# A gated cross-attention block: the line of deviations turned earlier, key scaling shared with GpSimd, the value's gating moved to ScalarE and GpSimd

**Profile.** One profiled execution on the slowest core, in us unless ns is written; L12 is line 12 of the kernel. 1 busy time (PEld: TensorE's weight loads), 2 busy tenths in 40 slices (PEclk: granted clock), 3 DMA queues, 4 the chain that ended last, 5 costly groups with the idle time before them and its releaser, 6 DMA issues.

```text
span 325.4 us, 6158 instructions
## 1 busy us (share of the span) xinstructions
PE 282.7 (87%) x1845; PEld 241.5 (74%) x1845; DVE 239.3 (74%) x657; ACT 202.1 (62%) x533; POOL 113.9 (35%) x280
## 2 busy tenths in 40 slices
PE   7293988898999798989898996999799998999883
PEld 7182876788778687878787875878587888887783
DVE  0747586979797888888797948788697968685552
ACT  3131354758686768686867765486866868585753
POOL 1132032343525161616161531516153442322340
PEclk9788799999999999999999995999999999999999
DMA  6850958374656748292919285292928080300001
GB/s 170 270 149 10 299 167 250 99 220 131 201 166 140 227 96 271 80 288 55 295 39 297 55 211 151 68 296 54 269 54 239 3 235 9 125 16 3 17 2 32
DMA packets 50753, 46.85 MB, mean 144 GB/s; under 512 B 3872, under 2 KB 48544, under 8 KB 50720
## 3 DMA queue, kind: packets, MB, share of 16 engines
q1 hardware_dynamic: 49872, 45.60, 49.4%
q10 hardware_dynamic: 848, 0.86, 1.0%
HBM read 44.11 MB, written 2.34 MB: 143 GB/s over the span
## 4 chain that ended last, share of the span: by engine, by line
issue 23%; PE 21%; DMA 17%; DVE 14%; ACT 8%; POOL 8%; POOLq 0%; DVEq 0%; ACTq 0%
DMA rstd_rows<-rstd_line 14%; PE s_ps L552 9%; PE n_ps L602 6%; POOL r L489 4%; DVE keys_t L1063 4%; DMA rstd_line<-rstd_t 3%; DVE stats L1013 3%; DVE tops L1075 2%; ACT probs L856 2%; PE n_ps L626 1%; PE n_ps L609 1%; PE n_ps L659 1%; PE s_ps L528 1%; PE s_ps L677 1%; ACT gate_log L896 1%
## 5 line engine op out<-in xcount | busy, mean ns | idle before, releaser
L602 PE MATMUL n_ps<-raw,probs 128*128 128x130 f32 x780 | 118.1, 280 | 16.6 <-DVE o L1122 16.6
L602 PEld LDWEIGHTS n_ps<-raw,probs 128*128 128x128 f32 x780 | 108.0, 192 | 30.5 <-DVE o L1122 19.9
L552 PE MATMUL s_ps<-q,keys_t 128*128 128x256 f32 x416 | 113.4, 388 | 5.8 <-DVE joined L1087 5.3
L856 ACT ACTIVATE probs<-s_ps,log_rstd 128x256 f32<-128x256 f32 x208 | 79.1, 498 | 9.6 <-PE s_ps L575 9.6
L552 PEld LDWEIGHTS s_ps<-q,keys_t 128*128 128x128 f32 x416 | 70.7, 194 | 12.3 <-issue 6.2
L489 POOL TENSOR_TENSOR r<-ve,minus_half 128x2 f32<-128x2 f32 x32 | 22.7, 710 | 102.5 <-DVE ve L1148 102.5
L1087 DVE TENSOR_TENSOR joined<-joined,s_ps 128x256 f32<-128x256 f32 x80 | 33.7, 421 | 13.9 <-PE s_ps L552 7.5
L1013 DVE BATCH_NORM_STATS2 stats<-raw 128x6 f32<-128x256 f32 x112 | 42.6, 416 | 0.0
L1063 DVE TENSOR_TENSOR keys_t<-ct,rstd_rows 128x1664 f32<-128x1664 f32 x15 | 28.4, 1892 | 18.8 <-DMA rstd_rows<-rstd_line 18.8
L1075 DVE TENSOR_TENSOR tops<-tops,s_ps 128x512 f32<-128x512 f32 x48 | 32.8, 682 | 10.1 <-PE s_ps L552 6.3
L864 ACT ACTIVATE y<-x,shift,r 128x128 f32<-128x128 f32 x32 | 14.0, 486 | 14.0 <-DVE shift L1179 14.0
(11 more groups left out here) (119 smaller groups left out, 427.3 us busy)
## 6 DMA issues: line engine op xcount, KB each, us to landing
raw<-in_ctx SPq DMA_DIRECT2D x15, 832.0 KB, 10.1
ct<-in_ctx_t SPq DMA_DIRECT2D x15, 832.0 KB, 8.0
rstd_rows<-rstd_line SPq DMA_DIRECT2D x15, 832.0 KB, 6.2
xt<-in_x_t SPq DMA_DIRECT2D x16, 128.0 KB, 7.7
out_x<-result SPq DMA_DIRECT2D x16, 128.0 KB, 1.9
xq<-in_x SPq DMA_DIRECT2D x15, 128.0 KB, 9.6
raw<-in_ctx SPq DMA_DIRECT2D x1, 448.0 KB, 6.6
raw<-in_ctx SPq DMA_DIRECT2D x1, 384.0 KB, 3.7
```

The lines of the kernel that those rows point to most:

```text
L552: nc.tensor.matmul(scores_at(i), keys_t[p][:, i * P:(i + 1) * P], q[p][:, :], start=begins, stop=True, skip_group_check=True).then_inc(sco ...
L602: last = nc.tensor.matmul(u_at(c, t), probs[c.parity][0:r, i, t * P:(t + 1) * P], raw[c.ring][0:r, i, :], start=n == 0, stop=n == KT - 1, ...
L856: nc.scalar.activation(probs[p][:, i, :], scores_at(i), ACT.Exp, bias=log_rstd[p][:, i:i + 1]).then_inc(exp_done, 1)
```

**Timings so far.**

- time, median of 3: 327.21 us (326.46 to 330.82)
- profiled execution: 327.24 us, span 325.4 us
- TensorE (PE) busy: 282.7 us, 87%
- VectorE (DVE) busy: 239.3 us, 74%
- ScalarE (ACT) busy: 202.1 us, 62%
- GpSimd (POOL) busy: 113.9 us, 35%
- chain that ended last: issue 23%, PE 21%, DMA 17%, DVE 14%, ACT 8%, POOL 8%
- largest line of that chain: DMA rstd_rows<-rstd_line, 14%
- mean granted TensorE clock: 0.969 of full

**Computes.**

```python
def _layernorm(x, w, b): ...            # over the last axis, eps 1e-5
q = _layernorm(layernorm(x), ln1_w, ln1_b)
k = _layernorm(ctx, ln2_w, ln2_b)
v = _layernorm(ctx, ln3_w, ln3_b)
probs = softmax(einsum('bqd,bkd->bqk', q, k) / inv_scale_factor)
out = _layernorm(einsum('bqk,bkd->bqd', probs, v), ln4_w, ln4_b)
x = x + tanh(g_xattn) * out
y = layernorm(x);  y_prev = y shifted by one row, zeros first
xr = mu_r * y + (1 - mu_r) * y_prev;  xk = mu_k * y + (1 - mu_k) * y_prev
r = sigmoid(xr @ W_r.T);  k = xk @ W_k.T
x = x + tanh(g_ffn) * (r * (square(relu(k)) @ W_v.T))
```

**Modification.** The line of the batch after next is turned after centre_o, where VectorE waits for GpSimd's root of the fourth norm, and no longer at the end of the iteration; its read is issued ahead of the store. VectorE scales key tiles 0 to 7, GpSimd tiles 8 to 12, with a semaphore of its own. ScalarE copies the value out of PSUM, times the gate's tanh, into a new tile, and GpSimd multiplies it by the gate (the last batch keeps VectorE's one instruction). At the start, the first six tiles' statistics come ahead of the constants and of the query's statistics, ScalarE's roots come ahead of its queries, the second batch's statistics ahead of the maxima, and the late constants are prepared after the second batch's keys are scaled.

```diff
+VECTOR_KEYS = 8
@@ sync: load_keys(c)
                 if not c.first(2):
                     sp.wait_ge(keys_done, c.shift(-2).upto(1, 1))
+                    if not c.first(3):
+                        sp.wait_ge(keys_rest_done, c.shift(-2).upto(1, 0))
@@ sync: iteration
                 do(write_line, new)
+                do(read_rows, new)
                 do(store, old)
-                do(read_rows, new)
@@ gpsimd
+            def scale_keys_rest(c):
+                p, tiles = c.parity, slice(VECTOR_KEYS, KT)
+                pool.wait_ge(rows_in[p], c.loads())
+                pool.wait_ge(ct_in[p], c.loads())
+                if not c.first(2):
+                    pool.wait_ge(scores_done, c.shift(-2).upto(KT, KT))
+                nc.gpsimd.tensor_tensor(tile_order(keys_t[p][:, :], tiles), line_order(ct[p][:, :], tiles),
+                                        line_order(rstd_rows[:, :, :].rearrange("p g r -> p (g r)"), tiles),
+                                        ALU.mult).then_inc(keys_rest_done, 1)
+
+            def gate_value(c):
+                pool.wait_ge(kv_evac, c.upto(1, 1))
+                pool.wait_ge(gate_done, c.upto(1, 1))
+                if not c.first(1):
+                    pool.wait_ge(result_done, c.upto(1, 0))
+                nc.gpsimd.tensor_tensor(gated[:, :, :].rearrange("p t d -> p (t d)"), kv[:, :], gate[:, :],
+                                        ALU.mult).then_inc(gated_done, 1)
@@ gpsimd: iteration
                 do(query_bias, nxt)
                 if not prev.last():
                     do(residual_with_bias, prev)
+                do(scale_keys_rest, nxt)
                 if b.n == 0:
                     query_roots(new)
                 do(newton, new)
                 do(root, prev, 0)
                 do(root, prev, 1)
+                if not old.last():
+                    do(gate_value, old)
+                    do(final, old)
                 do(query_roots, third)
-                if not old.last():
-                    do(final, old)
@@ tensor: scores(c, i)
+                    if i == VECTOR_KEYS:
+                        pe.wait_ge(keys_rest_done, c.upto(1, 0))
@@ tensor: transpose_y(c)
-                    pe.wait_ge(gated_done, c.upto(1, 0))
+                    pe.wait_ge(kv_evac, c.upto(1, 0))
@@ scalar
+            def copy_value(c):
+                act.wait_ge(kv_done, c.upto(1, 1))
+                if not c.first(1):
+                    act.wait_ge(gated_done, c.upto(1, 0))
+                nc.scalar.activation(kv[:, :], half_ps, ACT.Copy, scale=column(TGF)).then_inc(kv_evac, 1)
@@ scalar: iteration
                     gates()
-                    queries(new)
                     roots(new)
                     load_late_constants()
                     return
                 if b.n == -1:
+                    queries(nxt)
                     copy_queries(nxt)
...
-                for n in range(3, KT):
+                for n in range(3, 6):
+                    do(exponentials, b, n)
+                if not old.last():
+                    do(copy_value, old)
+                for n in range(6, KT):
                     do(exponentials, b, n)
@@ vector: turn_rstd(c)
                     dve.wait_ge(keys_done, c.shift(-1).upto(1, 1))
+                    dve.wait_ge(keys_rest_done, c.shift(-1).upto(1, 0))
@@ vector: normalise_keys(c)
-                p, tiles = c.parity, slice(0, KT)
+                p, tiles = c.parity, slice(0, VECTOR_KEYS)
@@ vector: iteration
                 if b.n == -2:
+                    statistics(new, range(0, FIRST_TILES // 2))
+                    query_constants()
                     statistics_x(new)
-                    query_constants()
-                    statistics(new, range(0, PAIRS - 1))
+                    statistics(new, range(FIRST_TILES // 2, PAIRS - 1))
...
                     statistics_x(new)
+                    statistics(new, range(0, PAIRS - 1))
                     maximum(nxt, 1)
-                    statistics(new, range(0, PAIRS - 1))
                     maximum(nxt, 2)
-                    gate_constants()
                     return
...
+                do(maximum, b, 3)
                 if b.n == 0:
                     turn_rstd(nxt)
-                do(maximum, b, 3)
...
                 do(normalise_keys, nxt)
                 if b.n == 0:
+                    gate_constants()
...
                 do(centre_o, prev)
-                if not (prev.last() or old.last()):
-                    do(gated_value, old)
+                do(turn_rstd, new)
                 do(add_residual, prev)
...
                 do(maximum, nxt, 2)
+                do(read_values, b, 0)
                 do(statistics, third, range(5, PAIRS - 1))
-                do(turn_rstd, new)
-                do(read_values, b, 0)
```

More of the change, by code:

```diff
@@ L166, in build @@
         k_relu, k_sq = sb("k_relu", [P, SQ]), sb("k_sq", [P, SQ])
+        kv = sb("kv", [P, SQ])
         gated = sb("gated", [P, QT, D])
@@ L209, in build @@
         keys_done = sem("keys_done")
+        keys_rest_done = sem("keys_rest_done")
         qx_done = sem("qx_done")
@@ L249, in build @@
         kv_done = sem("kv_done")
+        kv_evac = sem("kv_evac")
         gated_done = sem("gated_done")
@@ L1180, in shift_x1, with last_gated @@
                                                ALU.mult).then_inc(shift5_done, 1)
-            def gated_value(c):
+            def last_gated():
+                c = Batch(B - 1)
                 dve.wait_ge(kv_done, c.upto(1, 1))
                 dve.wait_ge(gate_done, c.upto(1, 1))
-                if not c.first(1):
-                    dve.wait_ge(result_done, c.upto(1, 0))
+                dve.wait_ge(result_done, c.upto(1, 0))
                 nc.vector.scalar_tensor_tensor(gated[:, :, :].rearrange("p t d -> p (t d)"), half_ps, column(TGF),
@@ L1263, in iteration @@
                 do(shift_x1, prev)
-                if prev.last():
-                    gated_value(old)
                 if old.last():
-                    gated_value(old)
+                    last_gated()
                     last_final()
```

**Outcome.** The edit saved 5.8% of the run time.

The changed kernel takes 307.8 us (median of 4, 306.01 to 308.75) against 326.83 us before: a ratio of 0.9423 (95% interval 0.9373 to 0.9473), or about 19 us less. The profiled execution took 306.01 us, with a span of 304.2 us. The times of kernels are medians of all executions; a ratio leaves out those few that ran some per cent longer at a lower granted clock.

What follows compares the result with a forecast made beforehand. The prediction took TensorE to bound the kernel's middle, held up once per batch by a loop through DRAM. It summed 327.2 - 13 (waits between batches) - 5 (start) = 309 us, range 302 to 319 us.

Steps and rivals of the forecast that it cites:

- Why the rows were late: Each batch: line turned last, rows return late, VectorE waits 18.8 us in all, TensorE 16.6 us; turning earlier recovers 12 to 14.
- the 12 to 14 forecast: Between batches: of TensorE's 16.6 us of waiting for the attention sums to be read, 12 to 14 us are taken back.
- the short wait that was to stay: Each batch: a short TensorE wait between reading the attention sums and overwriting their bank stays; no size given.
- The start: Kernel start: roots no longer behind queries (15.37 us), maxima not behind late constants; TensorE's 5.3 us idle mostly goes, about 5 us.
- Lighter VectorE: Each batch: VectorE's share of the keys falls to 8/13, from 1.89 to about 1.2 us, and the gating leaves it.
- The gating on ScalarE and GpSimd: Each batch: the gating leaves VectorE and ScalarE's extra copy fits its idle time; no separate size given.
- The keys on GpSimd: Each batch: GpSimd scales five key tiles, 640 columns, in an estimated 1.8 us, in time before the next batch's ninth score tile.
- the outcome that was feared: GpSimd gets rows late or slows VectorE's maxima; ninth score tile waits about 1 us per batch, 16 in all: about 325 us.

**Why the kernel became faster, and where the prediction was right and wrong.**

The main cause is the place of one 0.2 us instruction. VectorE's transpose of the line of deviations starts a round trip through DRAM (a write of 1.4 us and a read of about 6 us), and it stood last in the iteration. Turned around the root of the fourth norm instead, with its read ahead of the store and nothing else changed, the kernel took 314.17 us in place of 325.99 us. The changed kernel with the turn, its read and the reading of the first half of the sums at their old places took 326.03 us: no gain at all, though there the key split and the moved gating also do harm, for with the new start alone the kernel before took 319.18 us. The new start is the second cause: turn and start together took 304.86 us.

- **Why the rows were late (right in mechanism, in part lucky in size).** The prediction said that VectorE's wait for the rows, 18.8 us in all, made it read the attention sums late, and that TensorE's 16.6 us of waiting came from there. After the change the first wait is gone and the second is 4.1 us. So this wait fell by 12.5 us, within the 12 to 14 forecast, and the short wait that was to stay did stay, 0.29 us in each of 14 batches. The intervals between batches fell by nearly the same, from 262.0 to 249.6 us, but not for that reason alone. TensorE's idle time in them fell by 9.5 us only, from 20.9 to 11.4 us, because other gaps grew. The other 2.8 us are busy time, 241.1 us before and 238.3 us after for the same 1583 matmuls. Some 2.3 us of it stand in one batch of the kernel before, in which the longest wait (3.40 us) was followed by a stretch at a granted clock of 0.50. The prediction had no term for either. It also said that the read of the rows no longer stands behind the wait of the store. In the kernel before it did not wait for that: in one batch the store was out by 168.92 us, and the read went at 169.54 us, when the write of the line had landed.
- **The start (right in kind, too small).** It was put at about 5 us, TensorE's single idle stretch of 5.3 us. The whole chain moved: ScalarE's first query activation came at 12.03 in place of 15.37 us, TensorE no longer waited for the maxima, and the first copy of the top's rows came 8.9 us sooner. The prediction put the activation down to the order of ScalarE's roots and queries. The trace shows VectorE instead: its first instruction waited until 8.16 us for the queries' rows and starts after the change at 4.49 us on the first context tiles, so that TensorE's product for the activation, which waited for a matrix from VectorE, begins at 11.30 in place of 14.14 us. The next interval took 2.4 us more, so some 6.5 us stayed; the kernel before with the new start alone measured 6.8 us (319.18 against 325.99 us).
- **Lighter VectorE (its worth was not separated, and one half of it was misjudged).** The prediction listed the smaller share of keys and the gating that leaves VectorE among the things that help. The turn and the start alone reach 304.86 us, a ratio of 0.9345 where the full change has 0.9423; the two intervals overlap, so the other parts gain nothing that can be measured together. Their traces differ by 0.2 us in each steady batch, 16.40 against 16.59 us.
- **The gating on ScalarE and GpSimd (the step that failed).** The prediction counted the gating among the things that help VectorE, said that ScalarE's extra copy fits its idle time, and did not ask what GpSimd's multiplication would hold up. Neither half came free. GpSimd multiplies right behind the root of the fifth norm, just when VectorE is to compute the shift from that root, and ScalarE's copy runs between two exponentials, where ScalarE has no idle time. In the changed kernel (start us, us):

```profile
150.14 0.47 ACT L892 ACTIVATE kv<-s_ps,cols 128x256 f32<-128x256 f32 x1
...
152.90 0.73 POOL L479 TENSOR_TENSOR gated<-kv,gate 128x256 f32<-128x256 f32 x1
152.97 0.68 DVE L1219 SCALAR_TENSOR_TENSOR shift<-st,r 128x2 f32<-128x2 f32 x1
...
153.01 0.65 ACT L844 ACTIVATE tops<-s_ps 128x512 f32<-128x512 f32 x1
...
153.69 0.88 ACT L899 ACTIVATE y<-x,shift,r 128x128 f32<-128x128 f32 x2
```

  The shift ended at 153.65 us, 0.02 us after the multiplication (152.90 + 0.73 = 153.63 us); in the kernel before it took 0.16 us. ScalarE's copy of the tops, which stands ahead of y in ScalarE's program, ended at 153.66 us, so that a short shift alone would have brought y no sooner. Behind y stands TensorE's transpose of it, for which the weight loads waited 6.8 us in all. With the gating back on VectorE, and so neither the copy nor the multiplication, the same part of a batch reads:

```profile
150.94 0.67 ACT L843 ACTIVATE tops<-s_ps 128x512 f32<-128x512 f32 x1
...
151.52 0.16 DVE L1214 SCALAR_TENSOR_TENSOR shift<-st,r 128x2 f32<-128x2 f32 x1
...
151.72 0.88 ACT L898 ACTIVATE y<-x,shift,r 128x128 f32<-128x128 f32 x2
```

  Counted from the batch's copy of the top's rows, y starts 6.92 us in (151.72 - 144.80) and no longer 7.43 us (153.69 - 146.26). A steady batch took 16.19 us in place of 16.59 us, and the kernel 302.81 us: a ratio of 0.9269 in place of 0.9423. So moving the gating cost about 0.4 us in each batch; how much of it is due to the copy and how much to the held-up shift was not separated. Without the key split the same move cost only 0.13 us in a batch, and why is open.
- **The keys on GpSimd (right in time, small in worth).** The estimate for 640 columns was 1.8 us and the measured median 1.55 us; TensorE never waited for them at the ninth tile, so the outcome that was feared, a wait of 1 us there in each batch, did not come. With the gating on VectorE, the steady batch is 16.19 us with the split and 16.40 us without it; the ratios, 0.9269 (0.9225 to 0.9314) and 0.9345 (0.9288 to 0.9403), overlap. While the gating sat on GpSimd the split was worth nothing: 16.53 us in a steady batch without it, 16.59 us with it.

The total, 309 us forecast and 307.8 us measured, is so close in part by luck: the start gave more than 5 us, the slow clock of one batch before added to the gain, and the gating took some back.

**What to carry to other kernels.**

When a small result has to travel through DRAM, look at where its first instruction stands in its engine's program: moving it from the end of the iteration to a gap that already exists, with the read behind it freed of the store, was worth 11.8 us here, and taking work off the engine that waited was not needed for that. Before moving work to GpSimd or ScalarE, look in the timeline at that very moment: a gap in GpSimd's own row says nothing about a small VectorE instruction on the chain beside it, and idle time that ScalarE has elsewhere in the batch is no room between its exponentials. And test the parts of a combined change one by one: of the four here two made the gain, one added a little by its intervals (0.2 us in a batch), and one cost.

**What the runs showed of the hardware.**

VectorE and GpSimd hold each other up in some pairs of instructions and not in others. GpSimd's Newton step on 13 columns takes 0.21 us by itself and 1.00 us where VectorE's keys run:

```profile
145.92 1.00 POOL L422 TENSOR_SCALAR newton_a<-newton_b 128x13 f32<-128x13 f32 x1 [0.22 <-POOL newton_b L417]
```

VectorE's 1.21 us on the keys began at 145.65 us, so it ended at 146.86 us and the Newton step 0.06 us later. In the changed kernel with all 13 key tiles on VectorE (1.89 us), that step took 1.59 us. VectorE's maxima, which read one operand from PSUM, kept their pace beside GpSimd's keys (142.51 to 144.05 us): three of them took 1.47 us from 142.62 us on, as in the kernel before.

The Trainium skill, SBUF — State Buffer, section "SBUF: two separate sides", says that the two engines share a pair of ports as an exclusive lock: a VectorE instruction with two SBUF inputs and a GpSimd instruction that reads SBUF can't hold it together, "the other fully blocks". The trace agrees: the shift (two SBUF inputs) ended 0.02 us after GpSimd's multiplication, the Newton step 0.06 us after VectorE's keys, and the maxima, with one input in SBUF, were not slowed.
